# Weights loaded one stage ahead, first contexts loaded in the stage in front, and one barrier less per boundary

## The diff under test

Two kept tiles hold the weights of all stages but `mods` and `experts`, in turns. Each stage loads the weights of the next in the list while it runs; a cross stage does so in its fifth period after element 0 (`b == 4`). The first context of a cross attention is loaded in `mid` or `pre3`, into tiles that outlive that stage. The second of the two barriers at a stage's end is gone.

```diff
@@ Stage.__exit__
                     nc.all_engine_barrier()
                     for s in self.sems:
                         nc.gpsimd.sem_clear(s)
-                    nc.all_engine_barrier()
@@ new helpers
+        ORDER = ["pre0", "mid0", "kv0", "post0", "pre1", "mid1", "kv1", "post1", "pre2", "pre3", "kv3", "post3"]
+        WB = [keep(f"weights{s}", [P, max(WEIGHTS[n][1] - WEIGHTS[n][0] for n in ORDER[s::2])]) for s in range(2)]
+        weights_ready = [top.enter_context(nc.semaphore(f"weights_ready{s}")) for s in range(2)]
+        def load_weights(sp, i):
+            if i < len(ORDER):
+                a, b = WEIGHTS[ORDER[i]]
+                sp.dma_start(WB[i % 2][:, 0:b - a], weights[:, a:b]).then_inc(weights_ready[i % 2], 16)
+        def next_weights(sp, name):
+            load_weights(sp, ORDER.index(name) + 1)
+        def weights_of(name):
+            return WB[ORDER.index(name) % 2]
+        def wait_weights(pe, name):
+            i = ORDER.index(name)
+            pe.wait_ge(weights_ready[i % 2], 16 * (i // 2 + 1))
+        def load_tokens_of(sp, xn, t): ...
+        def load_channels_of(sp, xt, t): ...
+        def first_context(sp):
+            if XN is None:
+                load_channels_of(sp, XT, 0)
+            else:
+                load_tokens_of(sp, XN, 0)
@@ mods, SyncE
                     sp.dma_start(X[:, :, :], x.rearrange("b t c -> t b c")).then_inc(x_in, 16)
+                    load_weights(sp, 0)
@@ mid (and pre3 likewise; pre, post and pre2 without first_context, post3 without either)
-                W = st.sb("w", [P, 3 * P])
-                w_in = st.sem("w_in")
+                W = weights_of(weights_name)
...
-                        weights_in(sp, W, weights_name, w_in)
+                        first_context(sp)
+                        next_weights(sp, weights_name)
...
-                        pe.wait_ge(w_in, OPEN + 16)
+                        wait_weights(pe, weights_name)
@@ cross_attend
-                W = st.sb("w", [P, 2 * P])
-                xt = st.sb("ctx_channels", [P, KW])
+                W = weights_of(kv)
+                xt = XT
...
-                    xn = st.sb("ctx_tokens", [P, CHUNKS, P])
+                    xn = XN
...
-                        weights_in(sp, W, kv, w_in)
                         def load_tokens(t):
-                            sp.wait_ge(xnT_ps, at(t * 3))
-                            ...
+                            if t > 0:
+                                sp.wait_ge(xnT_ps, at(t * 3))
+                                sp.sem_inc(passed, 1)
+                                load_tokens_of(sp, xn, t)
...
+                            if b == 4:
+                                next_weights(sp, kv)
@@ the loop over the stages
+            if n in (2, 7, 13):
+                ctx_scope = ExitStack()
+                XT = ctx_scope.enter_context(nc.sbuf_tensor(f"cross_ctx_channels_{n}", [P, CHUNKS * P], F32))
+                if n > 2:
+                    XN = ctx_scope.enter_context(nc.sbuf_tensor(f"cross_ctx_tokens_{n}", [P, CHUNKS, P], F32))
             s()
+            if n in (3, 8, 14):
+                ctx_scope.close()
```

More of the change, by code:

```diff
@@ L159, in weights_in, with load_tokens_of, load_channels_of @@
             sp.dma_start(tile[:, :], weights[:, a:b]).then_inc(sem, 16)
+        ORDER = ["pre0", "mid0", "kv0", "post0", "pre1", "mid1", "kv1", "post1", "pre2", "pre3", "kv3", "post3"]
[12 more added lines that the diff above has]
+            pe.wait_ge(weights_ready[i % 2], 16 * (i // 2 + 1))
+        def load_tokens_of(sp, xn, t):
+            sp.dma_start(xn[:, 0:CHUNKS - 1, :],
+                         ctx_n[t, 0:(CHUNKS - 1) * P, :].rearrange("(c p) d -> p c d", p=P)).then_inc(ctx_in, 16)
+            sp.dma_start(xn[:, CHUNKS - 1, :], ctx_n[t, CTX - P:CTX, :]).then_inc(ctx_in, 16)
+        def load_channels_of(sp, xt, t):
+            sp.dma_start(xt[:, 0:(CHUNKS - 1) * P], ctx_t[t][:, 0:(CHUNKS - 1) * P]).then_inc(ctx_in, 16)
+            sp.dma_start(xt[:, (CHUNKS - 1) * P:CHUNKS * P], ctx_t[t][:, CTX - P:CTX]).then_inc(ctx_in, 16)
+        def first_context(sp):
[3 more added lines that the diff above has]
+                load_tokens_of(sp, XN, 0)
         with Stage("mods") as st:
@@ L283, in pre @@
                 nw = 3 if bq else 2
-                W = st.sb("w", [P, nw * P])
-                w_in = st.sem("w_in")
+                W = weights_of(weights_name)
                 norm = Norm(st, "ln", eps)
@@ L452, in post @@
             with Stage(name) as st:
-                W = st.sb("w", [P, 10 * P])
+                W = weights_of(weights_name)
                 hid = st.sb("hidden", [P, 4, GT])
-                w_in = st.sem("w_in")
                 res = Residual(st, "o", bo, None)
@@ L876, in cross_attend @@
             KW = CHUNKS * P
-            TAIL0 = CTX - P
             TBLK = 4 * P
@@ L942, in cross_attend @@
                 den = st.sb("denominators", [P, NHALF, TOK])
-                W = st.sb("w", [P, 2 * P])
-                xt = st.sb("ctx_channels", [P, KW])
-                prepared, w_in = st.sem("prepared"), st.sem("w_in")
+                W = weights_of(kv)
+                xt = XT
+                prepared = st.sem("prepared")
                 k_ps, v_ps = st.sem("k_ps"), st.sem("v_ps")
@@ L996, in _ @@
                     def _(sp):
-                        weights_in(sp, W, kv, w_in)
                         def load_tokens(t):
-                            sp.wait_ge(xnT_ps, at(t * 3))
[L1001 to L1004, removed]
+                            if t > 0:
+                                sp.wait_ge(xnT_ps, at(t * 3))
+                                sp.sem_inc(passed, 1)
+                                load_tokens_of(sp, xn, t)
                         def load_channels(t):
[L1007 to L1010, removed]
+                            if t > 0:
+                                sp.wait_ge(v_ps, at(t * 3))
+                                sp.sem_inc(passed, 1)
+                                load_channels_of(sp, xt, t)
                         def period(b, r, prev, now, nxt, prep, soon, load):
@@ L1108, in _ @@
                     def _(pe):
-                        pe.wait_ge(w_in, OPEN + 16)
+                        wait_weights(pe, kv)
                         def bank_empty(kind, u, k, b):
@@ L1356, in pre2 @@
             with Stage("pre2") as st:
-                W = st.sb("w", [P, 2 * P])
-                w_in = st.sem("w_in")
+                W = weights_of("pre2")
                 norm = Norm(st, "ln", 1e-5)
@@ L1365, in _ @@
                     def _(sp):
-                        weights_in(sp, W, "pre2", w_in)
+                        next_weights(sp, "pre2")
                     @block.vector
@@ L1388, in _ @@
                     def _(pe):
-                        pe.wait_ge(w_in, OPEN + 16)
+                        wait_weights(pe, "pre2")
                         for g in range(NG):
@@ L1784, in pre3 @@
             with Stage("pre3") as st:
-                W = st.sb("w", [P, P])
-                w_in = st.sem("w_in")
+                W = weights_of("pre3")
                 norm = Norm(st, "ln", 1e-5)
@@ L1792, in _ @@
                     def _(sp):
-                        weights_in(sp, W, "pre3", w_in)
+                        first_context(sp)
+                        next_weights(sp, "pre3")
                     @block.vector
@@ L1810, in _ @@
                     def _(pe):
-                        pe.wait_ge(w_in, OPEN + 16)
+                        wait_weights(pe, "pre3")
                         for g in range(NG):
@@ L1815, in _ @@
                             pe.wait_ge(q_out, OPEN + g)
-                            pe.matmul(ps[:, 3, 0:GT], W[:, :], norm.h[:, :], start=True, stop=True).then_inc(q_ps, 1)
+                            pe.matmul(ps[:, 3, 0:GT], W[:, 0:P], norm.h[:, :], start=True, stop=True).then_inc(q_ps, 1)
                     @block.scalar
@@ L1828, in post3 @@
             with Stage("post3") as st:
-                W = st.sb("w", [P, 2 * P])
-                w_in, out_done = st.sem("w_in"), st.sem("out_done")
+                W = weights_of("post3")
+                out_done = st.sem("out_done")
                 res = Residual(st, "o", "bo3", None)
@@ L1835, in _ @@
                     def _(sp):
-                        weights_in(sp, W, "post3", w_in)
                         for g in range(NG):
@@ L1851, in _ @@
                     def _(pe):
-                        pe.wait_ge(w_in, OPEN + 16)
+                        wait_weights(pe, "post3")
                         res.product(pe, 0, ps[:, 0, :], W)
@@ L1874, in build @@
         ]
-        KT = V0 = None
+        KT = V0 = XT = XN = None
         for n, s in enumerate(stages[:last]):
```

## The program it belongs to

```python
def layer_0_and_1(x, c, context):              # 16 heads of 8 channels
    shift_a, scale_a, gate_a, shift_m, scale_m, gate_m = split(silu(c) @ W_mod + b_mod)
    h = ln(x) * (1 + scale_a) + shift_a
    x = x + gate_a * (mha(h @ Wq, h @ Wk, h @ Wv) @ W_o + b_o)
    kv = context                               # layer 1: ln(context)
    x = x + mha(ln(x) @ Wqc + bq, kv @ Wkc + bk, kv @ Wvc + bv) @ W_co + b_co
    h = ln(x) * (1 + scale_m) + shift_m
    return x + gate_m * (gelu(h @ W1 + b1) @ W2 + b2)

def layer_2(x, c, context):                    # one head of 128 channels
    nx = ln(x)
    evidence = softmax((nx @ Wq) @ (context @ Wk).T / sqrt(128)) @ (context @ Wv)
    comb = concat(nx, evidence, c)
    routed = sum(experts(comb) * softmax(comb @ router_W + router_b))
    return x + sigmoid(gate(comb)) * (routed @ out_w + out_b)

def layer_3(x, context, c):
    return x + mha(ada_ln(x, c) @ Wq, ada_ln(context, c) @ Wk, ada_ln(context, c) @ Wv) @ Wp + bp
```

## Where the time went without the edit

| what | value |
|---|---|
| median of 3 runs | 5136.39 us (5135.99 to 5139.17) |
| the profiled execution | 5139.64 us, its span 5137.9 us |
| granted TensorE clock, mean | 0.89 |
| PE busy | 4291.9 us, 84% |
| VectorE (DVE) busy | 3840.2 us, 75% |
| ScalarE (ACT) busy | 3057.5 us, 60% |
| GpSimd (POOL) busy | 1918.8 us, 37% |
| time to landing of a context of tokens in a cross stage | 4.6 us (median) |

### Its profile

How to read it: one execution, slowest core, us unless ns; L and a number is a source line. 1 busy time by engine, 2 the same in 40 slices (tenths; PEclk the granted TensorE clock), 3 DMA queues, 4 the chain that set the end, 5 groups by cost and what they waited for, 6 DMA issues and landing times. The chain is left out here.

```text
span 5137.9 us, 164634 instructions
## 1 busy us (share of the span) xinstructions
PE 4291.9 (84%) x66734; PEld 2532.0 (49%) x66734; DVE 3840.2 (75%) x7190; ACT 3057.5 (60%) x6807; POOL 1918.8 (37%) x2298
## 2 busy tenths in 40 slices
PE   4769999999975758999999987687864999999997
PEld 3535555555533524555555543366542555555553
DVE  3878888888834867888988874343346888888985
ACT  1526777777742525777777773243432777777774
POOL 2233333333202226565655620000005565565650
PEclk6569999999986568999999998698976999999998
DMA  1224444444300213444444420255003344444431
GB/s 43 62 53 104 105 100 102 102 106 106 74 6 21 62 34 90 97 103 89 100 95 97 100 48 6 68 171 150 1 1 85 87 100 94 96 101 88 100 86 30
DMA packets 377238, 406.35 MB, mean 79 GB/s; under 512 B 111260, under 2 KB 293916, under 8 KB 376232
## 3 DMA queue, kind: packets, MB, share of 16 engines
q1 hardware_dynamic: 376488, 395.82, 33.6%
HBM read 131.28 MB, written 2.25 MB: 26 GB/s over the span
## 5 line engine op out<-in xcount | busy, mean ns | idle before, releaser
L1338 DVE TRANSPOSE_TENSOR_REDUCE cross_block_max<-cross_psum 128x25 f32<-128x800 f32 x2304 | 2268.5, 1005 | 397.2 <-PE cross_psum L1146 357.4
L1278 ACT ACTIVATE cross_prob<-cross_psum 128x400 f32<-128x400 f32 x4608 | 2065.4, 501 | 456.2 <-PE cross_psum L1190 285.4
L1202 PE MATMUL cross_psum<-cross_prob,cross_v_and_ones 128*32 128x200 f32 x18432 | 1278.7, 348 | 79.0 <-DVEq L552 68.1
L1146 PE MATMUL cross_psum<-cross_q_packed,cross_k_packed 64*128 64x100 bf16 x18432 | 828.0, 209 | 126.0 <-DVE cross_block_max L1338 116.8
L1146 PEld LDWEIGHTS cross_psum<-cross_q_packed,cross_k_packed 64*128 64x128 bf16 x18432 | 479.4, 95 | 918.1 <-DVE cross_block_max L1338 481.6
L1190 PE MATMUL cross_psum<-cross_q_packed,cross_k_packed 64*128 64x100 bf16 x18432 | 821.1, 206 | 53.1 <-ACT cross_prob L1278 33.8
L1092 POOL CAST cross_k_part<-cross_k_rest 128x512 bf16<-128x512 f32 x288 | 177.0, 615 | 1251.6 <-ACT cross_k_rest L1251 1251.6
L1190 PEld LDWEIGHTS cross_psum<-cross_q_packed,cross_k_packed 64*128 64x128 bf16 x18432 | 545.6, 94 | 172.2 <-ACT cross_prob L1278 79.4
L1202 PEld LDWEIGHTS cross_psum<-cross_prob,cross_v_and_ones 128*32 128x32 f32 x18432 | 367.1, 108 | 281.3 <-DVEq L552 77.6
L1169 PE MATMUL cross_psum<-cross_ctx_channels,cross_w 128*128 128x512 f32 x576 | 342.2, 679 | 37.1 <-DMA cross_ctx_channels<-in_ctx_t 25.6
L1094 POOL TENSOR_TENSOR cross_k_rest<-cross_k_rest,cross_k_part 128x512 f32<-128x512 f32 x288 | 333.9, 1159 | 53.9 <-POOL cross_k_part L1095 36.0
(11 more groups left out here) (210 smaller groups left out, 4920.5 us busy)
## 6 DMA issues: line engine op xcount, KB each, us to landing
cross_k_packed<-cross_k_part SPq DMA_DIRECT2D x576, 384.0 KB
cross_ctx_tokens<-in_ctx_n SPq DMA_DIRECT2D x64, 704.0 KB, 4.6
attend_ctx_channels<-in_ctx_t SPq DMA_DIRECT2D x32, 722.0 KB, 8.2
cross_ctx_channels<-in_ctx_t SPq DMA_DIRECT2D x32, 704.0 KB, 5.3
attend_ctx_tokens<-in_ctx_n SPq DMA_DIRECT2D x32, 665.5 KB
cross_q_packed<-cross_q_part SPq DMA_DIRECT2D x576, 25.0 KB
self_q_packed<-self_q_part SPq DMA_DIRECT2D x96, 100.0 KB
self_k_packed<-self_k_part SPq DMA_DIRECT2D x96, 100.0 KB
```

Of the source, the lines that this page charges most:

```text
L1146: mm = pe.matmul(flat[:, o:o + TOK], kx[rn][rows, pr, k0:k0 + P], qx[rn][rows, pr, :], start=True, stop=True, tile_position=(a * SLOT, 0))
L1202: mm = pe.matmul(ps[32 * j:32 * j + 32, SUM, half_ * 2 * TOK:(half_ + 1) * 2 * TOK], v[rv][:, c0:c0 + 32], prob[:, k % PROBS, :, j * TOK:( ...
L1278: act.activation(prob[:, k % PROBS, a, :], ps[:, bank_of("S", u, a, r), 0:GT], ACT.Exp, scale=ISQ).then_inc(prob_ready, 1)
L1338: dve.tensor_reduce(bmax[:, u, :], flat[:, base:base + 2 * GT].rearrange("p (k i) -> p k i", i=32), AX.X, ALU.max, apply_transpose=True).t ...
```

## Timing with the edit

Change in run time: -0.31%.

| what | before | changed |
|---|---|---|
| median, 6 runs each | 5136.19 us | 5118.01 us (5113.59 to 5121.91) |
| the profiled execution, its span | 5139.64, 5137.9 us | 5121.11, 5119.3 us |
| granted TensorE clock, mean | 0.890 | 0.892 |

The ratio to the kernel before is 0.9969 with a 95% interval of 0.9956 to 0.9981, so between 10 and 23 us less. The busy times of PE, DVE, ACT and POOL are those of before to within 1 us; what changed is waiting.

What follows compares the result with a forecast made beforehand. The prediction took the gain to lie only at the stage boundaries, in waits there: 15.8 (weights) + 0.5 (early contexts) + 4 (barrier) + 1 (semaphores) = 21 us less, so 5115 us, range 5106 to 5122.

Steps and rivals of the forecast that it cites:

- Weights: At the start of both mid, both post and the last stage: waits for the stage's own weights go, 15.8 us.
- Barrier: At 17 stage boundaries: the barrier that goes costs about 0.25 us each, 4 us in all.
- the semaphores: In twelve stages: one semaphore less to set and clear, about 1 us in all.
- Early contexts: At the cross stages' starts: almost no gain, as packing waits for VectorE's 10.3 us fill; 0.5 us, in the first.
- The rival: Over the whole kernel: TensorE's clock granted worse, one per cent more PE busy time, 43 us, about 5158 us; slower: chance 0.03.

## Looking back

### Why the prediction was right, and where it was off

The prediction was 21 us less, 5115 us; measured were 18 us less, 5118.01 us. The main cause is the one it named: five stages began with a wait for their own weights, and now the weights are there. With that part of the change alone the kernel took 5125.75 us beside 5139.95, a ratio of 0.9969 (0.9959 to 0.9979), which is the ratio of the whole change; the intervals are wide enough to hide the 5 us of the barrier.

That the sum came within 3 us is in part chance. Between the two profiled executions the five stages are shorter by 12.5 us and the boundaries by 5.7; the rest of their difference of 18.6 us is the cross stages (3.3 us shorter), the first stage (1.7 longer), attend2 (2.6 longer) and the other stages (1.4 shorter), which cancel and most of which no run ties to the change.

*Weights, forecast at 15.8 us.* In the trace of before the first product stood behind the issue of its weights by 2.39 us in the first mid stage, 3.81 in the first post, 2.94 in the second mid, 4.76 in the second post and 2.13 in the last stage: 16.0 us. All of it went: those products now start about 0.1 us behind the barrier. The five stages became shorter by 15.4 us with the weights alone and by 15.6 with weights and barrier, but by 12.5 in the profile of the changed kernel itself. Over all traces the size was right: from the mean of the three that load each stage's weights in that stage, in front of anything else, to the mean of the four that load them ahead, the five stages are shorter by 15.2 us. For the one execution it was too large, and most of what is missing there is in the first post stage, shorter by 1.83 us and not by 3.8. Two views of the first 25 us of that stage show why. First the stretches: us, busy time and count of PE, PEld, DVE, ACT and POOL, the granted clock, the DMA's share and GB/s, and the busy sums of the whole stage. Of the kernel before:

```profile
1455.80:1480.80 25.00, 14.76 (x39) 7.70 (x39) 8.81 (x36) 4.75 (x9) 2.14 (x3) 0.72 0.09 26
...
sum 109.20, PE 85.80 PEld 45.30 DVE 50.60 ACT 31.29 POOL 8.18; mean PE 42.90 PEld 22.65 DVE 25.30 ACT 15.64 POOL 4.09
```

Of the changed kernel:

```profile
1450.20:1475.20 25.00, 18.57 (x46) 9.84 (x47) 10.77 (x41) 6.17 (x13) 2.13 (x3) 0.64 0.03 8
...
sum 107.30, PE 87.81 PEld 46.51 DVE 50.62 ACT 31.29 POOL 8.17; mean PE 43.90 PEld 23.25 DVE 25.31 ACT 15.64 POOL 4.08
```

Of the changed kernel without the early contexts, where this stage was shorter by 5.0 us:

```profile
1451.60:1476.60 25.00, 18.52 (x50) 9.84 (x51) 11.09 (x43) 6.15 (x13) 2.11 (x3) 0.78 0.03 8
...
sum 104.10, PE 84.54 PEld 44.94 DVE 50.62 ACT 31.22 POOL 8.15; mean PE 42.27 PEld 22.47 DVE 25.31 ACT 15.61 POOL 4.08
```

The clock has two levels, 1.2 and 2.4 GHz. PE comes out of 8 to 12 us of idleness, and over the first 5 us of the stage the granted clock was 0.50, 0.50 and 0.58 of full speed in these three executions, so the lower level for all or most of that time. Over the 25 us its mean was 0.72, 0.64 and 0.78; for the same work PE was busy 85.80, 87.81 and 84.54 us in the stage. The timeline of PE shows the price in the first eight hidden products, of the changed kernel:

```profile
1462.84 4.16 PE L528 MATMUL post_psum<-post_ln_h,weights 128*128 128x400 f32 x8
```

and of the one without the early contexts:

```profile
1464.09 3.79 PE L527 MATMUL post_psum<-post_ln_h,weights 128*128 128x400 f32 x8
```

A little later the changed kernel was slow again: the third group of output products took 2.39 us where the kernel before took 1.51. Between the changed kernel and the one without early contexts no instruction of this stage differs, but the clock does: over the first 15 us the changed kernel was granted 0.50 throughout and the other 0.55 to 0.77, from 20 to 25 us 0.72 and 1.00. The early contexts are not what slowed it: with them, and with only the first pre stage's weights loaded in their own stage again, the clock over the 25 us was 0.80 and the stage took 105.4 us. The Trainium skill, "TensorE: Matmul & The Clock Gate", Part 1, section "What's actually happening", says that the slow level is the default, that activity lifts it, and that for one kernel the number of slow matmuls at a start changes from run to run; the traces agree: over these 25 us the four kernels that load weights ahead, with the same instructions in this stage, were granted 0.64, 0.78, 0.79 and 0.80.

*Barrier, forecast at 4 us, and 1 us for the semaphores.* The boundaries are shorter by 5.73 us in the changed kernel; by 4.17 with the barrier alone and, through the semaphores that go, by 0.93 with the weights alone, which is 5.10 together. The size was right, but not for each boundary: with the barrier alone taken out, eleven of the 17 became shorter by 0.27 to 0.29 us, two by twice that and four not at all, where each had been put at 0.25. As a time of its own it can't be seen: with only that barrier taken out the kernel took 5138.32 us beside 5139.95, ratio 1.0000 (0.9990 to 1.0010).

*Early contexts, forecast at 0.5 us.* The argument was that VectorE's fills decide when a cross stage gets going, whether its context is there or not. It held for the start of the stages. In the second and third cross stage the first product of TensorE stands 22.0 to 22.3 us behind the release in all eight traces, with an early context or without. In the first cross stage there are three fills of 10.30 us, and the first reduction follows them; VectorE's timeline of the kernel before (its stage starts at 333.24 us):

```profile
336.19 10.30 DVE L1297 MEMSET cross_k_packed<- 128x12288 bf16 x1 [2.63 <-issue]
348.99 10.30 DVE L1350 MEMSET cross_k_packed<- 128x12288 bf16 x1 [2.51 <-issue]
361.80 10.30 DVE L1350 MEMSET cross_k_packed<- 128x12288 bf16 x1 [2.51 <-issue]
372.02 2.74 DVE L1338 TRANSPOSE_TENSOR_REDUCE cross_block_max<-cross_psum 128x25 f32<-128x800 f32 x3
```

and of the changed kernel (330.89 us), where TensorE's first projection starts 0.25 us behind the release (before: 4.88):

```profile
333.84 10.30 DVE L1329 MEMSET cross_k_packed<- 128x12288 bf16 x1 [2.63 <-issue]
346.65 10.30 DVE L1382 MEMSET cross_k_packed<- 128x12288 bf16 x1 [2.51 <-issue]
359.45 10.30 DVE L1382 MEMSET cross_k_packed<- 128x12288 bf16 x1 [2.51 <-issue]
369.67 1.85 DVE L1370 TRANSPOSE_TENSOR_REDUCE cross_block_max<-cross_psum 128x25 f32<-128x800 f32 x2
```

The reduction starts 38.78 us behind the release in both, and in the six other kernels that were run. The second element's reductions follow 24.5 to 25.3 us later, about 0.3 us earlier with an early context than without one. That this stage was 2.9 us shorter after the change need not be the context's doing: over eight traces it took 1112.5 to 1124.3 us, any one element behind the second taking between 31.6 and 36.4 us without a pattern, and it was 2.91 us shorter with the weights alone as well. With the contexts loaded early, but behind the weights, and nothing else changed, the total was 0.9999 (0.9989 to 1.0009) of before. The four traces with an early context lie at 1112.5 to 1116.2 us in that stage and the four without at 1116.1 to 1124.3, with means of 1114.3 and 1119.5, so a few us behind its start are not ruled out; no total shows them. The two shortest, 1112.5 and 1113.2 us, are also the two with a granted clock of 0.97 over the stage; the others have 0.96. Whether the early context has a part in that is open.

*The rival, a clock granted worse and 5158 us.* It did not come: the mean clock is 0.892 after 0.890. The clock did take something back, but in the first post stage, and some 2 us.

*What was not forecast* is scatter: attend2 took 286.2 us before and 286.5 to 290.8 in the other seven traces, with the same instructions. In the second post stage the length goes with the granted clock: over the four kernels that load its weights in it, it took 108.1 us at 0.88, 108.5 at 0.88, 108.6 at 0.86 and 112.0 at 0.83. A difference of 2 us in one stage of one pair of profiles was no sign of a cause here.

### What to carry to other kernels

Price a prefetch by the first instruction that waits: take issue to first use from the timeline in each stage, and count only the stages where nothing else is as late. Here five of twelve loads counted (16.0 us by the rows, 15.4 measured in the stages), and three early contexts of 768 KB brought nothing that a total shows (less than 6 us), because at the start of each cross stage fills of 10.3 us stood in front of their use. Where two loads share a queue, issue first the one that is waited for: contexts in front of the weights made the mid stages 5.5 us longer, and behind them the mid stages were as long as before.

### What was not expected of the hardware

The first stage, which ends when x has landed, took 18.16 to 19.93 us over eight traces, with and without another load behind x. TensorE's granted clock over the first 25 us of the first post stage was 0.64 in one kernel and 0.78 in another whose instructions there are the same, and the stage took 107.4 us in the one and 104.2 in the other: a difference almost as large as the 3.8 us that its wait for weights had been.
